# Wider token-sum products, an earlier transpose and a third-last batch finished by VectorE in a graph-attention and expert kernel

**Profile.** How to read it: one execution, slowest core, us unless ns; L and a number is a source line. 1 busy time by engine, 2 the same in 40 slices (tenths; PEclk the granted TensorE clock), 3 DMA queues, 4 the chain that set the end, 5 groups by cost and what they waited for, 6 DMA issues and landing times. The chain is left out here.

```text
span 275.3 us, 6305 instructions
## 1 busy us (share of the span) xinstructions
PE 255.5 (93%) x1882; PEld 227.5 (83%) x1882; DVE 231.0 (84%) x648; ACT 223.8 (81%) x510; POOL 153.2 (56%) x226
## 2 busy tenths in 40 slices
PE   7998998998889999999989899999999999999990
PEld 4677887898889898899979657999999999999990
DVE  5499999999999999999999774397777777777766
ACT  2287889999999999999999568759878888888732
POOL 3535297777976688787559510154443333334555
PEclk9999999999999999999999959999999999999998
DMA  5999566643466345450000024757445455553113
GB/s 101 200 260 199 104 94 110 112 89 73 77 114 111 65 91 83 76 76 4 4 4 0 0 76 141 218 188 253 161 162 176 163 177 168 170 176 116 42 44 109
DMA packets 40706, 31.57 MB, mean 115 GB/s; under 512 B 2416, under 2 KB 36624, under 8 KB 40672
## 3 DMA queue, kind: packets, MB, share of 16 engines
q1 hardware_dynamic: 31936, 21.72, 24.7%
q0 software_dynamic: 8736, 9.45, 22.4%
HBM read 27.48 MB, written 4.20 MB: 115 GB/s over the span
## 5 line engine op out<-in xcount | busy, mean ns | idle before, releaser
L1270 PE MATMUL banks<-whx,prob_t 128*128 128x129 f32 x512 | 67.9, 277 | 2.8 <-ACT h_att L990 2.6
L1270 PEld LDWEIGHTS banks<-whx,prob_t 128*128 128x128 f32 x512 | 61.8, 192 | 5.6 <-issue 5.5
L387 POOL TENSOR_SCALAR x_all<-x_all,rstd,nb 128x128 f32<-128x128 f32 x56 | 41.3, 748 | 2.9 <-POOL nb L376 2.7
L1146 ACT ACTIVATE logit<-logit,nb,rstd 128x128 f32<-128x128 f32 x60 | 24.8, 485 | 19.9 <-POOL nb L452 19.9
L1018 ACT ACTIVATE prob_t<-banks 128x512 f32<-128x512 f32 x64 | 38.1, 639 | 1.8 <-PE banks L1255 1.7
L1255 PE MATMUL banks<-ident,logit 128*128 128x128 f32 x256 | 36.6, 274 | 3.0 <-DVE logit L537 2.8
L447 POOL TENSOR_SCALAR veps<-mv 128x4 f32<-128x4 f32 x15 | 6.7, 449 | 51.8 <-DVE mv L850 51.8
L370 POOL TENSOR_TENSOR rstd<-var,minus_half 128x8 f32<-128x8 f32 (+1 forms) x20 | 34.8, 1740 | 0.5
L1255 PEld LDWEIGHTS banks<-ident,logit 128*128 128x128 f32 x256 | 29.1, 141 | 5.0 <-DVE logit L537 4.6
L1446 PEld LDWEIGHTS banks<-w2s,masked_even 128*128 128x128 f32 x256 | 29.8, 192 | 0.7
L1446 PE MATMUL banks<-w2s,masked_even 128*128 128x128 f32 x256 | 29.9, 275 | 0.0
(11 more groups left out here) (151 smaller groups left out, 580.4 us busy)
## 6 DMA issues: line engine op xcount, KB each, us to landing
adj_sb<-in_adj_dram POOLq DMA_DIRECT2D x16, 512.0 KB, 6.9
w_pair<-w_parts SPq DMA_DIRECT2D x30, 256.0 KB, 2.3
x_all<-in_x_dram SPq DMA_DIRECT2D x16, 256.0 KB, 3.1
w2r<-in_L_ffn_W_dram SPq DMA_DIRECT2D x32, 128.0 KB, 2.2
out_dram<-prob_t SPq DMA_DIRECT2D x15, 256.0 KB, 2.3
w_parts<-in_L_ffn_W_dram SPq DMA_DIRECT2D x1, 1024.0 KB, 10.7
b_mix<-b_spread POOLq DMA_DIRECT2D x1, 704.0 KB, 7.5
out_dram<-prob_t SPq DMA_DIRECT2D x4, 64.0 KB, 1.6
```

The lines of the kernel that those rows point to most:

```text
L387: nc.gpsimd.tensor_scalar(x_all[:, b, tile], x1_all[:, b, tile], rstd12[c % 4][:, 1, t:t + 1], nb2[c % 2][:, t:t + 1], ALU.mult, ALU.add). ...
L1146: nc.scalar.activation(zn[par][:, tile], zs[par][:, tile], ACT.Identity, bias=nb3[par][:, t:t + 1], scale=rstd3[par][:, t:t + 1]).then_inc ...
L1270: last = nc.tensor.matmul(into[:, 0:D + 1], prob_t[:, t, c * P:(c + 1) * P], whx[b % 3][:, c, 2:WHX], start=(c == 0), stop=(c == T - 1))
```

**Timings so far.**

| what | value |
|---|---|
| median of three executions | 277.6 us (276.28 to 278.32) |
| profiled execution: its time, its span | 277.08 us, 275.3 us |
| TensorE matmul busy | 255.5 us (93%) |
| VectorE busy | 231.0 us (84%) |
| ScalarE busy | 223.8 us (81%) |
| GpSimd busy | 153.2 us (56%) |
| mean granted TensorE clock | 0.984 |
| TensorE clock, slices 23 to 25 of 40 | 9, 5, 9 tenths |

**Task.**

```python
x = x + elu(softmax(where(adj > 0, leaky_relu(si + sj), -9e15)) @ Wh)      # Wh of layernorm(x)
x2 = layernorm(x)
logits = mean(x2, axis=1) @ Wr + br            # one row of 8 router logits for each batch
w = softmax(logits); loads = w.sum(axis=0) * N
w = softmax(w * where(loads > capacity, capacity / loads, 1))
top_w, top_i = top_k(w, 2); top_w = softmax(top_w)
y = sum over the two experts of top_w * (gelu(x2 @ W1[e] + b1[e]) @ W2[e] + b2[e])
out = x + layernorm(y + x2) * gamma + beta
```

**Patch.** The token sums multiply by 128 columns of ones in place of one, and one column of the result is copied. The four transposes of batch 13 move from behind the router product to the place between the sums of batch 13 and 14, with one unread product fewer there and two more behind the transposes of batch 14. VectorE copies the two sums after it has scaled tiles 2 and 3 of the last batch. ScalarE copies and splits batch 13's and the second batch's operands ahead of the first router exponential. Batch 13's last norm is finished by VectorE by tiles, with (z - mean) times gamma first and the inverse deviation after it; GpSimd and ScalarE leave out their part of it.

```diff
-        WARM = (3, 0, 1, 1, 6)
+        WARM = (2, 0, 1, 3, 6)
...
             def norm3(b):
...
+                if b == END - 1:
+                    pool.wait_ge(s_pch3, base + 1)
+                    nc.gpsimd.tensor_tensor(rstd3[par][:], veps3[:], minus_half[:], ALU.pow).then_inc(s_pch3, 1)
+                    return
...
-            dve.wait_ge(s_rps, 1)
-            nc.vector.tensor_copy(x2_sum[:, B - 3:B - 1], dst_ps[:, 0:2]).then_inc(s_sums, 1)
             scale_x2_last(2)
             scale_x2_last(3)
+            dve.wait_ge(s_rps, 1)
+            nc.vector.tensor_copy(x2_sum[:, B - 3:B - 1], dst_ps[:, 0:2 * P:P]).then_inc(s_sums, 1)
             split_w1_lo(2)
...
-            link(nc.vector.tensor_copy(x2_sum[:, B - 1:B], r_ps[:, 64:65]))
+            link(nc.vector.tensor_copy(x2_sum[:, B - 1:B], r_ps[:, P:P + 1]))
...
+            def gamma_tile_before(t):
+                b, par, tile = END - 1, (END - 1) % 2, slice(t * D, (t + 1) * D)
+                if t == 0:
+                    dve.wait_ge(s_mv3, T * b + T)
+                    dve.wait_ge(s_zg, b)
+                nc.vector.scalar_tensor_tensor(out=zn[par][:, tile], in0=zs[par][:, tile], scalar=mv3[par][:, t, 0:1],
+                                               in1=gamma_bc[:], op0=ALU.subtract, op1=ALU.mult).then_inc(s_zg_before, 1)
+            def out_tile_before(t):
...
+                last = nc.vector.scalar_tensor_tensor(out=out_sb[par][:, tile], in0=zn[par][:, tile],
+                                                      scalar=rstd3[par][:, t:t + 1], in1=x1_all[:, b, tile], op0=ALU.mult,
+                                                      op1=ALU.add)
+                if t == T - 1:
+                    last.then_inc(s_o, 1)
+            for t in range(T):
+                gamma_tile_before(t)
+            for t in range(T):
+                out_tile_before(t)
             sum_z(END)
             stats3(END)
             aggregate3(END)
-            scale_gamma(END - 1)
-            finish(END - 1)
             last_stats(0)
             last_stats(1)
-            dve.wait_ge(s_zg, END)
...
             split_hi(0)
+            copy_last_x2t(B - 3)
+            split_hi(1)
             act.wait_ge(s_rdve, router_steps["shifted"])
             nc.scalar.activation(r_exp[:], r_logit[:], ACT.Exp, bias=r_s1[:, 1:2],
                                  accum_out=r_s1[:, 2:3]).then_inc(s_ract, 1)
-            copy_last_x2t(B - 3)
             copy_last_x2t(B - 2)
-            split_hi(1)
...
-            norm_z(END - 1)
             norm_z(END)
...
             def sum_x2_tile(into, b, t):
-                return nc.tensor.matmul(into, x_all[:, b, t * D:(t + 1) * D], ones[:, 0:1], start=(t == 0),
-                                        stop=(t == T - 1))
+                return nc.tensor.matmul(into, x_all[:, b, t * D:(t + 1) * D], ones[:], start=(t == 0), stop=(t == T - 1))
...
             for t in range(T):
-                sum_x2_tile(dst_ps[:, 0:1], END - 1, t)
+                sum_x2_tile(dst_ps[:, 0:P], END - 1, t)
+            pe.wait_ge(s_hatt, T * (B - 1) + 1)
+            transpose_x2(B - 3)
             stay_warm(WARM[0])
...
             nc.tensor.matmul(r_ps[0:B, 0:E], x2_sum[:], wr_sb[:], start=True, stop=True).then_inc(s_rps, 1)
-            transpose_x2(B - 3)
             transpose_x2(B - 2)
             stay_warm(WARM[3])
```

More of the change, by code:

```diff
@@ L241, in gat_moe_kernel @@
         s_o_last = sem("last_out_ready")
+        s_zg_before = sem("third_last_zg_ready")
         s_zg = sem("zg_ready")
@@ L440, in norm3 @@
                 par = b % 2
-                base = 4 * b
+                base = 4 * b if b < END else 4 * b - 2
                 if b >= 1:
@@ L463, in _ @@
             b, par = B - 1, (B - 1) % 2
-            pool.wait_ge(s_pch3, 4 * (B - 1))
-            pool.wait_ge(s_zn, T * (b - 1))
+            pool.wait_ge(s_pch3, 4 * (B - 1) - 2)
+            pool.wait_ge(s_o, END)
             for t in range(T):
@@ L848, in aggregate3 @@
                     dve.wait_ge(s_pch3, 4 * (b - 1))
+                if b >= 2 and b == END + 1:
+                    dve.wait_ge(s_o, b - 1)
                 for t in range(T):
@@ L853, in scale_gamma @@
                 par = b % 2
-                dve.wait_ge(s_zn, T * b + T)
+                dve.wait_ge(s_zn, T * b + T if b < END else T * b)
                 if b >= 1:
@@ L863, in finish @@
                     dve.wait_ge(s_store[par], 16 * (b // 2))
-                dve.wait_ge(s_zg, b + 1)
+                dve.wait_ge(s_zg, b + 1 if b < END else b)
                 dve.wait_ge(s_x1b, b + 1)
@@ L921, in last_stats @@
                     dve.wait_ge(s_mv3, T * (B - 1))
-                    dve.wait_ge(s_pch3, 4 * (b - 1))
+                    dve.wait_ge(s_o, END)
                 dve.wait_ge(s_y_last, t + 1)
@@ L926, in last_stats @@
                 nc.vector.bn_aggr(mv3[par][:, t, :], bn3[:, t, :]).then_inc(s_mv3_last, 1)
+            def gamma_tile_before(t):
[6 more added lines that the diff above has]
+            def out_tile_before(t):
+                b, par, tile = END - 1, (END - 1) % 2, slice(t * D, (t + 1) * D)
+                dve.wait_ge(s_zg_before, t + 1)
+                if t == 0:
+                    dve.wait_ge(s_pch3, 4 * b + 2)
+                    dve.wait_ge(s_store[par], 16 * (b // 2))
+                    dve.wait_ge(s_x1b, b + 1)
+                last = nc.vector.scalar_tensor_tensor(out=out_sb[par][:, tile], in0=zn[par][:, tile],
[7 more added lines that the diff above has]
+                out_tile_before(t)
             sum_z(END)
@@ L1140, in norm_z @@
                 par = b % 2
-                act.wait_ge(s_pch3, 4 * b + 4)
+                act.wait_ge(s_pch3, 4 * b + 4 if b < END else 4 * b + 2)
                 if b >= 2:
@@ L1352, in sum_x2_tile @@
             def sum_x2_tile(into, b, t):
-                return nc.tensor.matmul(into, x_all[:, b, t * D:(t + 1) * D], ones[:, 0:1], start=(t == 0),
-                                        stop=(t == T - 1))
+                return nc.tensor.matmul(into, x_all[:, b, t * D:(t + 1) * D], ones[:], start=(t == 0), stop=(t == T - 1))
             def sum_last_tile(t):
                 pe.wait_ge(s_x2e, t + 1)
-                return sum_x2_tile(r_ps[:, 64:65], B - 1, t)
+                return sum_x2_tile(r_ps[:, P:2 * P], B - 1, t)
             pe.wait_ge(s_md, T * B)
@@ L1362, in _ @@
             for t in range(T):
-                sum_x2_tile(dst_ps[:, 0:1], END - 1, t)
+                sum_x2_tile(dst_ps[:, 0:P], END - 1, t)
+            pe.wait_ge(s_hatt, T * (B - 1) + 1)
+            transpose_x2(B - 3)
             stay_warm(WARM[0])
             pe.wait_ge(s_x2f, 1)
-            sum_x2_tile(dst_ps[:, 1:2], END, 0)
+            sum_x2_tile(dst_ps[:, P:2 * P], END, 0)
             pe.wait_ge(s_x2f, 2)
-            sum_x2_tile(dst_ps[:, 1:2], END, 1)
+            sum_x2_tile(dst_ps[:, P:2 * P], END, 1)
             pe.wait_ge(s_x2f, 3)
-            sum_x2_tile(dst_ps[:, 1:2], END, 2)
+            sum_x2_tile(dst_ps[:, P:2 * P], END, 2)
             pe.wait_ge(s_hatt, T * B)
@@ L1374, in _ @@
             pe.wait_ge(s_x2g, 1)
-            sum_x2_tile(dst_ps[:, 1:2], END, 3).then_inc(s_rps, 1)
+            sum_x2_tile(dst_ps[:, P:2 * P], END, 3).then_inc(s_rps, 1)
             sum_last_tile(2)
```

**Predicted.** A chain of small VectorE, ScalarE and TensorE steps was taken to pace the router stage, TensorE the expert products. A gain of 1.8 us less 0.6 us at the end gave 1.2 us, or 276.4 us, range 275.0 to 278.0.

**Outcome.** Change in run time: -0.65%.

| kernel | median | lowest to highest | executions |
|---|---|---|---|
| before | 277.48 us | 276.28 to 278.32 | 5 |
| changed | 275.09 us | 274.67 to 275.97 | 5 |

The ratio of changed to before is 0.9935, with a 95% interval from 0.9906 to 0.9964: 1.8 us less by the ratio (0.0065 times 277.48), 2.4 us by the two medians. The profiled execution of the changed kernel took 275.09 us with a span of 273.2 us.

A forecast was written before the change was run, and what follows sets the result against it.

The forecast's parts named there:

- second term: End of the kernel: VectorE's eight tile operations on the third-last batch were to delay the end by 0.6 us.
- router term: Router stage: first expert product at about 161.7 in place of 163.76, 2.1 us earlier, of which 1.8 us is kept.
- end term: Last norms: second-last batch's sum about 0.7 us later, two operations of about 0.67 us gone, 0.6 us of delay counted.
- The clock: Router stage: 128-column sums and transposes among them likeliest keep TensorE's clock up; six unread products fall from 2.77 to about 1.4 us.
- thinly busy stretch: Token sums: TensorE's granted clock was said to fall from 1.00 to 0.50 behind this stretch.
- these 2.1 us: Router stage: the first expert product's earlier start; some was to be lost to bias, gate and weight loads, 1.8 us kept.
- failed step: End: eight tile operations of 2.5 to 2.7 us make the second-last batch's sum about 0.7 us later, the end 0.6 us.

**Why the prediction was right in direction and range and wrong in its second term.**

The change took the kernel from 277.48 to 275.09 us, ratio 0.9935 (0.9906 to 0.9964), or 1.8 us less. It has two causes, of 1.2 and 0.7 us: the router stage no longer loses TensorE's clock and has a shorter order (with that part alone the kernel took 275.12 us where the kernel before took 276.44 us, ratio 0.9955, 1.2 us less), and at the end GpSimd's steps are no longer held up by two VectorE operations with both inputs in SBUF (with that part alone 275.94 us, ratio 0.9975, 0.7 us less; the interval, 0.9948 to 1.0003, just reaches no change, and the traces show 0.72 us). The prediction was 276.4 us, 1.2 us less, with a range down to 275.0 us: direction and range held, but as 1.8 us of gain less 0.6 us of loss, and the traces show a gain in both places. The range held by 0.09 us, and by luck in part: the router term was 0.6 us too high and the end term 1.3 us too low, and the two errors cancel in part.

- The clock was forecast to stay at 1.00 if the token sums had 128 columns and the transposes stood among them. It stayed: the six unread products in front of the expert stage took 1.46 us in place of 2.77 us, where 1.4 us was forecast. The columns did it. With one column again and all else as changed, the clock fell to 0.50 from about 157 to 160 us; with 128 columns and all else as before, it stayed at 1.00. The prediction had put the fall down to a thinly busy stretch. The runs do not bear that out: from 154 to 156 us TensorE was busy 1.96 of 2.00 us in the first of these kernels, where the clock then fell, and 1.78 of 2.00 us in the second, where it stayed.
- The first expert product was forecast 2.1 us earlier. Between the two profiled executions it came 2.66 us earlier, of which 0.47 us was there before the first token sum, in code that is the same in both; from that sum on it is 2.19 us (11.95 to 9.76 us). But the profile of before showed an execution with a long low stretch, from 157 to 164 us. With the same router code and only the end changed, the low stretch ended at about 160 us and the way took 10.60 us. A half of 28 executions of the kernel before, those with the lower mean clock, had a median of 277.1 us, the other half 275.9 us. So the one profile probably showed more to gain here than half of the executions had; in those the length of the low stretch was not seen.
- Of these 2.1 us the prediction kept 1.8, because bias, gate and weight steps move up less. From the first expert product to the last batch's second product the changed kernel took 1.02 us more (100.85 to 101.87 us), so of the 2.19 us 1.2 us is left. Of the 1.02 us, 0.61 is lost at the fourth batch, whose operand stands on VectorE behind the first bias add: the bias rows set out 2.27 us earlier, and the add ran only 0.80 us earlier, at 175.56 us, when their spread load had landed. Most of the rest is lost at the second batch, where TensorE now waits 0.44 us for its weights to land. So by these two traces what is kept was put 0.6 us too high. Other traces spread around this: with the router part alone the same stretch took 0.51 us more than before (101.36 us), and from the first token sum to the last batch's second product that kernel took 111.10 us, 1.70 us less than the trace of before with the long low stretch (112.80 us) and 0.73 us less than the one of the same router code with the short one (111.83 us). The 1.2 us by the times lies between the two. How much of the missing 0.6 us is the later loss, and how much the long stretch in the one profile, stays open.
- The failed step is the loss of 0.6 us at the end. It was argued that eight tile operations of 2.5 to 2.7 us make the second-last batch's sum 0.7 us late, and that its norm then goes on through GpSimd and ScalarE from there. The eight took 2.18 us (260.29 to 262.47), and the sum started 0.59 us ahead of TensorE's last group of products in place of 0.69 us, so it was 0.1 us late. And for the two operations of 128x512 that leave VectorE behind that sum, almost nothing was counted, as GpSimd's way was taken to be as long as before. It became shorter: GpSimd's first two steps took 0.20 and 0.19 us in place of 0.44 and 0.70 us, because VectorE's two operations with both inputs in SBUF were gone. The stretch from TensorE's last products to VectorE's end fell from 8.59 to 7.87 us, and it was 7.87 or 7.88 us in each of the three kernels with the new end as it is and 8.57 to 8.59 us in each of the three with the old. So the end gave 0.72 us where a loss of 0.6 us was forecast.
- That it is the inputs in SBUF was shown by putting two unread operations of 0.69 us each back into the changed kernel at the old place. With both inputs in SBUF the steps on GpSimd took 0.44 and 0.65 us and the end came 0.70 us later; with one input in PSUM they took 0.19 and 0.19 us and the end came 0.20 us later. The Trainium skill, page "SBUF — State Buffer", section "Who interferes with whom", has this rule for VectorE instructions with two SBUF inputs, and the traces agree with it.

How many of the 1.2 us of the router part are the clock and how many the order is known only for single executions: the order saved 0.55 and 0.64 us in two pairs of traces, the columns 0.20 or 0.29 us against a short low stretch and 1.55 us against the long one. What decides how long the stretch lasts in an execution stays open; it was not tried.

**What to carry to other kernels.**

When two operations leave VectorE, look at what GpSimd does beside them: here putting two such operations back cost 0.50 us through GpSimd's small steps, where VectorE's time alone cost 0.20 us. Read the granted clock ahead of a latency-bound stage by stretches, and not the busy share: with token sums of one column TensorE was busy 1.96 of 2.00 us in the stretch before the one in which its clock fell. And before a gain is read off one profile, see from several executions whether the stall there is always as long: the way through the router took 11.95 us in one execution and 10.60 us in another of the same code.

**What the runs showed of the hardware.**

- Eight token-sum products of one column took 1.02 us and eight of 128 columns 1.13 us, so the wider ones cost nearly nothing here. With one column the clock fell to 1.2 GHz between 156.5 and 157.5 us in all three traces that have it; with 128 columns it stayed at 2.4 GHz through the router stage in all five traces that have them.
- The low stretch ended at about 164 us in one execution of the old router code and at about 160 us in another, though TensorE was busy all the time from 158 to 160 us in both.
- The two small GpSimd steps on 128x4 elements ahead of the inverse root took 0.19 to 0.20 us where no such VectorE operation ran beside them, and 0.44 to 0.70 us beside VectorE operations of 128x512 with both inputs in SBUF. In the last three batches the inverse root that ran beside other VectorE operations took 1.01 us, and 1.33 to 1.51 us where such an operation ran beside it.
